# VectorE's operations for tiles 1 to 3 behind the last mask, and two groups of subtractions on VectorE instead of GpSimd

## The edit

GpSimd's eight subtractions are removed and stand in VectorE's list. ScalarE rounds the layer-1 weight in two halves, earlier. VectorE's operations for tiles 1 to 3 stand behind the last compare, and those for tile 0 (`levels(0)`, `dequantised(0)`) behind the first compare of the high pair.

```diff
@@ gpsimd
-            for k in range(KT):
-                pool.wait_ge(s["w1_hi_made"], k + 1)
-                pool.tensor_tensor(w1_lo[:, k, :], w1_raw[:, k, :], w1_hi[:, k, :].bitcast(F32), ALU.subtract
-                                   ).then_inc(s["w1_lo_made"], 1)
-            for g in range(NG):
-                pool.wait_ge(s["bd_hi_made"], g + 1)
-                pool.tensor_tensor(bd_lo[:, g, :], bd_raw[:, g, :], bd_hi[:, g, :].bitcast(F32), ALU.subtract
-                                   ).then_inc(s["bd_lo_made"], 1)
@@ scalar
+            def w1_high(k):
+                act.activation(w1_hi[:, k, :], w1_raw[:, k, :], ACT.Copy).then_inc(s["w1_hi_made"], 1)
             coded(0)
             coded(1)
+            act.wait_ge(w1_in, 16)
+            w1_high(0)
+            w1_high(1)
+            w01_high(1)
             w2t_high(1)
+            coded(2)
             w2t_high(2)
-            w01_high(1)
-            coded(2)
             w01_high(2)
+            coded(3)
             w2t_high(3)
-            coded(3)
             w01_high(3)
             for k in range(KT):
                 x_high(0, k)
+            w1_high(2)
+            w1_high(3)
...
-            act.wait_ge(w1_in, 16)
-            for k in range(KT):
-                act.activation(w1_hi[:, k, :], w1_raw[:, k, :], ACT.Copy).then_inc(s["w1_hi_made"], 1)
@@ vector
             compare_low(3)
-            dve.wait_ge(q4_in, 16)
-            levels(0)
             compare_low(4)
-            levels(1)
             compare_low(5)
-            dve.wait_ge(s2_in, 32)
-            dve.wait_ge(s["levels"], 2)
-            dequantised(0)
...
             compare_high(0)
+            dve.wait_ge(q4_in, 16)
+            levels(0)
+            dve.wait_ge(s2_in, 32)
+            dve.wait_ge(s["levels"], 1)
+            dequantised(0)
+            compare_high(1)
+            with_lora(0)
+            compare_high(2)
+            compare_high(3)
+            compare_high(4)
+            compare_high(5)
+            with_lora(1)
+            levels(1)
+            dve.wait_ge(s["levels"], 2)
             dequantised(1)
-            compare_high(1)
+            w01_low(1)
             dequantised(2)
-            compare_high(2)
-            with_lora(0)
-            compare_high(3)
             w2t_low(1)
-            compare_high(4)
-            with_lora(1)
-            compare_high(5)
             dequantised(3)
+            with_lora(2)
             w2t_low(2)
-            w01_low(1)
-            with_lora(2)
             w01_low(2)
+            with_lora(3)
             w2t_low(3)
-            with_lora(3)
             w01_low(3)
             for k in range(KT):
                 x_low(0, k)
...
             for k in range(KT):
+                dve.wait_ge(s["w1_hi_made"], k + 1)
+                dve.tensor_tensor(w1_lo[:, k, :], w1_raw[:, k, :], w1_hi[:, k, :].bitcast(F32), ALU.subtract
+                                  ).then_inc(s["w1_lo_made"], 1)
+            for k in range(KT):
                 x_low(1, k)
+
+            for g in range(NG):
+                dve.wait_ge(s["bd_hi_made"], g + 1)
+                dve.tensor_tensor(bd_lo[:, g, :], bd_raw[:, g, :], bd_hi[:, g, :].bitcast(F32), ALU.subtract
+                                  ).then_inc(s["bd_lo_made"], 1)
```

## What the kernel has to compute

```python
# layer 0, first weight: 512 x 512, quantised to a sorted code book of 32 values
lora_delta = lora_B @ lora_A * (LORA_ALPHA / LORA_RANK)
normalized = (weight + lora_delta).reshape(O, I // 128, 128) / exp(scale_log)
quantized  = cb[searchsorted((cb[:-1] + cb[1:]) * 0.5, normalized, side='left')]
w_eff      = (quantized * scale).reshape(O, I) + lora_delta
# layer 0, second weight: 4 bits, low and high nibbles interleaved
w = (q8 / 15.0) * (2.0 * weight_scale) - weight_scale
x = x + (x @ w_eff.T) @ w.T + bias
# layer 1: a dense weight with one of 32 rank-16 adapters per sequence, then a gated feed-forward
c = x @ W.T + b + ((x @ A[slot]) @ B[slot]) * 2
x = x + (silu(c @ W_gate.T) * (c @ W_up.T)) @ W_down.T
```

## The kernel as it stood

| what | value |
|---|---|
| time, median of 3 runs | 255.36 us (254.83 to 255.77) |
| time of the profiled execution | 255.15 us |
| its span | 253.4 us |
| PE (TensorE matmuls) busy | 247.8 us, 98% |
| DVE (VectorE) busy | 116.6 us, 46% |
| ACT (ScalarE) busy | 108.5 us, 43% |
| POOL (GpSimd) busy | 33.6 us, 13% |
| granted TensorE clock | 0.998 |

### Its profile

How to read it: one execution, slowest core, us unless ns; L and a number is a source line. 1 busy time by engine, 2 the same in 40 slices (tenths; PEclk the granted TensorE clock), 3 DMA queues, 4 the chain that set the end, 5 groups by cost and what they waited for, 6 DMA issues and landing times.

```text
span 253.4 us, 3435 instructions
## 1 busy us (share of the span) xinstructions
PE 247.8 (98%) x1126; PEld 198.9 (79%) x1126; DVE 116.6 (46%) x218; ACT 108.5 (43%) x207; POOL 33.6 (13%) x39
## 2 busy tenths in 40 slices
PE   7999999999999999999999999999999999999995
PEld 3457578888889888888888888888888888888894
DVE  4998868498822312522233222243622233322255
ACT  2575477924322522534335335334334334334330
POOL 1546464990000000000000000000000000000000
PEclk9999999999999999999999999999999999999999
DMA  6997259940000000000000000000400000000005
GB/s 171 269 336 204 61 138 410 379 150 0 0 0 3 0 0 0 3 0 0 0 0 0 0 0 0 0 0 1 166 4 0 0 0 0 0 0 0 0 0 166
DMA packets 10863, 15.58 MB, mean 62 GB/s; under 512 B 3620, under 2 KB 6692, under 8 KB 10852
## 3 DMA queue, kind: packets, MB, share of 16 engines
q1 hardware_dynamic: 9732, 13.77, 17.1%
q0 software_dynamic: 832, 1.57, 1.9%
q10 hardware_dynamic: 288, 0.11, 0.2%
HBM read 13.35 MB, written 2.10 MB: 61 GB/s over the span
## 4 chain that ended last, share of the span: by engine, by line
PE 80%; DVE 12%; ACT 4%; issue 2%; DVEq 0%
PE bank L996 19%; PE bank L995 19%; PE bank L1039 9%; PE bank L1041 9%; PE bank L919 5%; PE bank L920 5%; PE bank L921 5%; DVE ad_lo L721 3%; DVE x L730 2%; PE bank L892 2%; PE bank L936 1%; DVE x_lo L736 1%; ACT x_hi L405 1%; PE bank L884 1%; DVE above L608 1%
## 5 line engine op out<-in xcount | busy, mean ns | idle before, releaser
L996 PE MATMUL bank<-c_lo,gu_w 128*128 128x512 f32 x216 | 84.0, 389 | 0.0
L995 PE MATMUL bank<-c_hi,gu_w 128*128 128x512 f32 x216 | 84.0, 389 | 0.0
L788 DVE TENSOR_TENSOR h<-gact,bank 128x512 f32<-128x512 f32 x27 | 18.6, 689 | 85.4 <-PE bank L996 84.4
L995 PEld LDWEIGHTS bank<-c_hi,gu_w 128*128 128x128 f32 x216 | 40.6, 188 | 8.4
L996 PEld LDWEIGHTS bank<-c_lo,gu_w 128*128 128x128 f32 x216 | 40.6, 188 | 8.4
L1039 PE MATMUL bank<-h_hi,d_w 128*128 128x512 f32 x104 | 40.5, 389 | 0.0
L1041 PE MATMUL bank<-h_lo,d_w 128*128 128x512 f32 x104 | 40.5, 389 | 0.0
L467 ACT ACTIVATE gact<-bank 128x512 f32<-128x512 f32 x27 | 16.2, 599 | 43.1 <-PE bank L996 43.1
L473 ACT ACTIVATE h_hi<-h 128x512 fp32r<-128x512 f32 x27 | 17.1, 632 | 40.8 <-DVE h L788 40.8
L792 DVE TENSOR_TENSOR h_lo<-h,h_hi 128x512 fp32r<-128x512 f32 x27 | 18.7, 693 | 9.8 <-ACT h_hi L473 9.8
L1041 PEld LDWEIGHTS bank<-h_lo,d_w 128*128 128x128 f32 x104 | 19.5, 188 | 4.1
(11 more groups left out here) (145 smaller groups left out, 340.5 us busy)
## 6 DMA issues: line engine op xcount, KB each, us to landing
x<-in_x SPq DMA_DIRECT2D x4, 512.0 KB, 11.8
wg_raw<-in_wg SPq DMA_DIRECT2D x1, 1792.0 KB, 8.4
wu_raw<-in_wu SPq DMA_DIRECT2D x1, 1792.0 KB, 14.1
wd_raw<-in_wd SPq DMA_DIRECT2D x1, 1792.0 KB, 12.6
out_t<-x SPq DMA_DIRECT2D x7, 256.0 KB, 2.3
w<-in_w SPq DMA_DIRECT2D x4, 256.0 KB, 4.3
w_raw<-in_w SPq DMA_DIRECT2D x1, 1024.0 KB, 16.1
q<-in_q SPq DMA_DIRECT2D x1, 512.0 KB, 6.3
```

Source lines behind the costliest of these rows:

```text
L788: dve.tensor_tensor(h[:, parity, :], gact[:, parity, :], bank[2 * parity + 1][:, :], ALU.mult).then_inc(s["h_made"], 1)
L995: pe.matmul(bank[2 * parity + part][:, :], w, c_hi[:, k, tok], start=(k == 0), stop=False)
L996: mm = pe.matmul(bank[2 * parity + part][:, :], w, c_lo[:, k, tok], start=False, stop=(k == KT - 1))
```

## A guess before measuring

In the mask stage TensorE was taken to wait on VectorE, with masks then paced by the two-buffer hand-off of about 1.0 us. Sum: 255.4 - 1.9 + 0.3 - 0.35 = 253.4 us, range 252.5 to 254.9 us.

## Timing with the edit

Run time went down by 0.63%.

| | before | after |
|---|---|---|
| time, median | 255.47 us (254.83 to 255.92, 6 runs) | 253.88 us (253.17 to 254.46, 6 runs) |
| span of the profiled execution | 253.4 us | 251.8 us |

The ratio is 0.9937, with a 95% interval from 0.9915 to 0.9958: 1.6 us faster, by the times and by the spans, and somewhere between 1.1 and 2.2 us by the interval. The granted TensorE clock is 1.000 in the changed kernel; the 0.998 before comes from its last 1.4 us alone, when TensorE has nothing left to do, so the clock is not the difference.

A forecast was written before the change was run, and what follows sets the result against it.

The forecast's parts named there:

- The mask stage: Before and in the loop: masks every 1.0 instead of 1.27 us, saving 1.9 us when tile 0's product starts.
- ScalarE's early roundings: Just before the combined weight: ScalarE now rounds two parts of the layer-1 weight there, giving back 0.3 us.
- Thirteen operations behind the last mask: Behind tile 0's product: VectorE's operations for tiles 1 to 3, about 9.5 us, each part ready 0.6 to 0.9 us early.
- The subtractions: GpSimd's eight go to VectorE: cost 5 us, ad_lo returns 4, layer-1 sums no later, 0.35 us wait before 69.34 goes.
- The strongest way to the other side: Behind the last mask and at layer-1 sums: three waits and 1.2 us of late sums eat the gain, ending at 256.5 us.
- slow strided reading of the adapters: At VectorE's ad_lo: its 1.776 us comes from strided reading, not from GpSimd; part of the case ending at 256.5 us.
- a wait of TensorE for every low part: Behind the last mask: every hand-off ends in a TensorE wait of 0.7 us, three such; part of the 256.5 us case.

## Review

### Why the prediction was right in total, and wrong in two of its terms

Forecast were 253.4 us, with 252.5 to 254.9 as the range; measured were 253.88 us. The direction, the two places of the gain and the place of the loss were right. Two terms were mis-sized in opposite directions, by 0.66 and 0.34 us, so half of the larger error was cancelled, and that is luck.

**The main cause.** VectorE made TensorE wait between masks, because other operations stood between its compares; where they are gone, masks follow one another in 1.03 us instead of 1.27. With the order of VectorE's and ScalarE's lists alone changed the kernel took 254.22 us against 255.13 (0.9954, interval 0.9934 to 0.9973), and its trace ended 1.16 us earlier. GpSimd's eight subtractions moved to VectorE, with nothing else changed, gave 254.46 us (0.9976, 0.9962 to 0.9991), and 0.62 us in the trace.

**The mask stage: forecast 1.9 us, measured 1.24.** This step failed in size. From the first mask to the product of tile 0 the kernel took 17.81 us before and 16.57 after. The forecast counted seven gaps between masks, three low and four high, that would fall from 1.27 to about 1.0 us, and seven times 0.27 is its 1.9 (its split into 1.0 low and 0.9 high does not follow from its own pace, which gives 0.8 and 1.1). The pace was right, and the count was wrong. Three low gaps went from 3.80 to 3.08 us and three high ones, not four, from 3.79 to 3.02 us: 0.72 + 0.77 = 1.49 us in six gaps. Against them stands a cost that was left out: unpacking and dequantising tile 0 now both stand in the first gap of the high masks, which grew from 1.23 to 1.48 us (1.49 - 0.25 = 1.24), and adding its adapter part keeps the second one at 1.26. With tile 0's three operations behind the last mask instead, the last mask came 0.38 us earlier, but the kernel took 255.15 us, as much as before the change, since TensorE then waited for tile 0. The floor of 1.03 us is set by the two mask buffers: a compare starts only when TensorE has used the mask two before. With a third buffer TensorE did three and four masks in a row at 0.9 us, the product of tile 0 came 0.78 us earlier than in the changed kernel, and the kernel took 252.53 us (255.13 before).

**ScalarE's early roundings: forecast 0.3 us back, measured 0.33.** From 1.24 us at the product of tile 0, 0.91 were left at the first product with x (29.41 us from the first mask before, 28.50 after). TensorE waits there for the high part of the combined weight, which ScalarE starts at 39.00 us, straight behind two roundings of the layer-1 weight. With these back at their old place, and the subtractions back on GpSimd, where they start only later, the product came 0.24 us earlier.

**Thirteen operations behind the last mask would be in time: held.** TensorE did not wait for a low part of tiles 1 to 3. The forecast had each part ready 0.6 to 0.9 us early; the last low part ended 0.36 us ahead of TensorE's weight load for tile 1, 0.74 for tile 2 and 0.68 for tile 3. With tile 0's three operations put in front as well, the weight loads idled 0.87 us for tile 1's low part.

**The subtractions: mechanism right, gain forecast 0.35 us, measured 0.6 to 0.7.** The low parts of the down-projection adapters took VectorE 1.776 us each beside GpSimd's subtractions, and 0.682 us without them, in the same strided form. The forecast weighed 5 us of added work against 4 us given back and had the layer-1 sums start no later; with the subtractions alone moved they started 1.33 us earlier, counted from the first mask. The Trainium skill, in SBUF — State Buffer, section "Who interferes with whom", says that a VectorE instruction with two SBUF inputs contends with a GpSimd instruction that reads SBUF. The trace agrees, by the 1.776 and 0.682 us. The wait of TensorE that this removed was booked at 0.35 us, the idle time of the matmul row. From the weight load of the last product before the wait to the third load of the adapter product it was 1.19 us before and 0.57 after: 0.62 us lost. From the first product with x to the end it is 209.24 us before, 208.55 after, and 208.60 with the subtractions alone: 0.69 and 0.64 us. The matmul row shows about half of it, in part because a matmul is drawn 0.39 us long where the next can start 0.23 us behind it. The Trainium skill, in Perfetto Trace Analysis, section "Tensor Engine Instruction (MATMUL, LD_WEIGHTS)", says that TensorE's end times are estimated by the profiler, not observed; the 0.35 beside 0.62 us fits that.

**The sum.** Forecast: 1.9 - 0.3 + 0.35 = 1.95 us. Measured in the traces: 1.24 - 0.33 + 0.69 = 1.60 us, and 1.6 us in the times.

**The strongest way to the other side**, slow strided reading of the adapters or a wait of TensorE for every low part, did not come: the first is refuted by 0.682 us in the same form. The second is seen only with tile 0's three operations behind the last mask too, where the weight loads idled 1.28, 0.87 and 0.90 us. The price put on it, three waits of 0.7 us and 1.2 us of late sums, makes 256.7 us on top of the forecast 253.4, and not the 256.5 us given.

### What to carry to other kernels

Between two engines with two buffers the pace can have a floor of its own, the hand-off there and back (here 1.03 us, where TensorE alone needs 0.9); compute the gain of removed work down to that floor, not down to the consumer's pace, and count gap by gap what the new order takes out and what it puts in. Work moved to an engine can cost it almost nothing when the two engines had slowed each other: here VectorE got eight subtractions and was 1.1 us busier. Size a wait of TensorE by the distance between the weight loads on both sides of it, compared with the same loads where nothing waits, and not by the idle time of the matmul row.

### What the runs showed of the hardware

GpSimd's subtraction of 128 x 512 numbers took 1.29 us while VectorE was idle, VectorE's 0.68 us without GpSimd (0.6 us from one to the next). Beside each other they took 1.73 and 1.78 us, and each engine started one about every 1.7 us, so a pair cost a little less than the 1.29 + 0.6 us of both in turn. VectorE's operation became 2.6 times as long; GpSimd's grew by only a third. GpSimd's first four subtractions (line by source, kernel before) show the 1.29 us:

```profile
L264 POOL TENSOR_TENSOR w_lo<-w_raw,w_hi x4: 1280/1288/1603, 44.9 to 49.0; 128x512 fp32r<-128x512 f32 x4
```

The longest of the four, 1.60 us, is the first. It began while VectorE was in a subtraction of its own, which kept its 0.69 us. The last of the four began just ahead of the first `ad_lo` and kept its 1.29 us, and that `ad_lo` took 1.80 us. In both places the operation that began first kept its length (timeline, kernel before):

```profile
44.69 0.69 DVE L684 TENSOR_TENSOR x_lo<-x,x_hi 128x512 fp32r<-128x512 f32 x1
44.93 1.60 POOL L264 TENSOR_TENSOR w_lo<-w_raw,w_hi 128x512 fp32r<-128x512 f32 x1 [3.48 <-ACT w_hi L384]
...
49.00 1.29 POOL L264 TENSOR_TENSOR w_lo<-w_raw,w_hi 128x512 fp32r<-128x512 f32 x1
49.04 1.80 DVE L721 TENSOR_TENSOR ad_lo<-ad_raw,ad_hi 128x512 fp32r<-128x512 f32 x1 [3.67 <-ACT ad_hi L393]
```
